# One position table placed and copied, skewed rows read from DRAM

**Trace summary.** How to read it: one execution, slowest core, us unless ns; L and a number is a source line. 1 busy time by engine, 2 the same in 40 slices (tenths; PEclk the granted TensorE clock), 3 DMA queues, 4 the chain that set the end, 5 groups by cost and what they waited for, 6 DMA issues and landing times. The chain is left out here.

```text
span 6252.1 us, 121385 instructions
## 1 busy us (share of the span) xinstructions
PE 5853.5 (94%) x37810; PEld 3448.2 (55%) x37810; DVE 4373.6 (70%) x8484; ACT 3276.0 (52%) x6740; POOL 4323.8 (69%) x1447
## 2 busy tenths in 40 slices
PE   1888888699999999999999999999999999986899
PEld 1666666455555555555555555555555555533566
DVE  1666666587777787777777777777777777736540
ACT  0444444246666666666666666666666666641222
POOL 0333333368888888888888888888888888864453
PEclk9999999889999999999999999999999999997999
DMA  2222222411001101101110110110011000014432
GB/s 46 76 92 90 93 88 92 122 32 33 27 25 36 35 16 36 32 27 25 38 40 18 33 41 21 36 33 27 25 36 35 16 17 17 15 55 129 115 93 46
DMA packets 199805, 297.69 MB, mean 48 GB/s; under 512 B 40436, under 2 KB 164614, under 8 KB 196230
## 3 DMA queue, kind: packets, MB, share of 16 engines
q1 hardware_dynamic: 184206, 269.32, 15.2%
q0 software_dynamic: 12432, 19.38, 1.5%
q10 hardware_dynamic: 2664, 2.62, 0.2%
HBM read 166.35 MB, written 124.51 MB: 47 GB/s over the span
## 5 line engine op out<-in xcount | busy, mean ns | idle before, releaser
L1274 DVE TENSOR_REDUCE tops<-ps_m 128x1 f32<-128x448 f32 (+1 forms) x5600 | 3120.0, 617 | 906.6 <-PE ps_m L1177 856.9
L1250 ACT ACTIVATE prob<-ps_s 128x448 f32<-128x448 f32 (+1 forms) x5600 | 2613.3, 548 | 1749.5 <-PE ps_s L1113 1710.4
L1083 POOL TENSOR_TENSOR tile_sum<-prob 128x1792 f32<-128x1792 f32 x448 | 1803.0, 4025 | 658.3 <-ACT prob L1250 658.1
L1113 PE MATMUL ps_s<-queries,keys 97*128 97x448 f32 (+1 forms) x5600 | 2197.3, 397 | 13.7 <-ACT prob L1250 7.6
L1177 PE MATMUL ps_m<-keys,queries 96*128 96x448 f32 (+1 forms) x5600 | 2090.5, 380 | 35.9 <-DMA keys<-k_parts 20.6
L1083 POOL TENSOR_TENSOR tile_sum<-tile_sum,prob 128x1792 f32<-128x1792 f32 x448 | 1807.4, 4034 | 31.8
L1113 PEld LDWEIGHTS ps_s<-queries,keys 97*128 97x128 f32 (+1 forms) x5600 | 1041.6, 187 | 1154.6 <-ACT prob L1250 660.4
L1129 PE MATMUL ps_o<-prob,values 128*32 128x448 f32 x11200 | 1342.0, 551 | 3.0 <-ACT prob L1250 1.2
L1177 PEld LDWEIGHTS ps_m<-keys,queries 96*128 96x128 f32 (+1 forms) x5600 | 1061.6, 190 | 241.9 <-DVE tops L1274 85.6
L324 POOL TENSOR_TENSOR logit<-logit,top 112x896 f32<-112x896 f32 x112 | 194.6, 1738 | 462.1 <-DVE top L581 462.1
L1129 PEld LDWEIGHTS ps_o<-prob,values 128*32 128x32 f32 x11200 | 226.5, 108 | 379.4 <-issue 244.3
(11 more groups left out here) (182 smaller groups left out, 4171.2 us busy)
## 6 DMA issues: line engine op xcount, KB each, us to landing
queries<-q_parts SPq DMA_DIRECT2D x288, 160.0 KB, 3.3
keys<-k_parts SPq DMA_DIRECT2D x96, 392.0 KB, 7.2
xT<-in_x SPq DMA_DIRECT2D x56, 224.0 KB, 3.1
hidden<-h SPq DMA_DIRECT2D x28, 448.0 KB, 3.3
q_parts<-hi SPq DMA_DIRECT2D x56, 224.0 KB, 1.9
q_parts<-lo SPq DMA_DIRECT2D x56, 224.0 KB, 1.9
k_parts<-hi SPq DMA_DIRECT2D x56, 224.0 KB, 1.9
k_parts<-lo SPq DMA_DIRECT2D x56, 224.0 KB, 1.9
```

Of the source, the lines that this page charges most:

```text
L1083: nc.gpsimd.tensor_tensor(tile_sum[k % 2][:, :, :], left, prob[:, t % SLOTS, :, :], ALU.add).then_inc(summed, 1)
L1113: mm = nc.tensor.matmul(o[:, 0:CH], keys[x.u][:, j, at:at + k], queries[x.v][:, j, own:own + CH], start=True, stop=not last, skip_group_ch ...
L1250: nc.scalar.activation(prob[0:k, t % SLOTS, j, :], ps_s[0:k, score_bank(x.hm, i), 0:CH], ACT.Exp).then_inc(exp_done, 1)
L1274: nc.vector.tensor_reduce(tops[0:rows, j, r - blocks[0], c:c + 1], ps_m[0:rows, e % MB, 0:CH], AX.X, ALU.max).then_inc(m_used, 1)
```

**Timings so far.**

- time, median of 3 runs: 6252.09 us (6249.62 to 6258.36)
- profiled execution, own time: 6254.11 us
- its span: 6252.1 us
- TensorE (PE) busy: 5853.5 us, 94%
- VectorE, GpSimd, ScalarE busy: 70%, 69%, 52%
- mean granted clock of TensorE: 0.978 of full speed
- first matmul starts: 116.87 us

**Reference program.**

```python
# windows: one 7x7 table by relative position, and masks in the last row and column of windows
wei = wei + pos_emb[rel[..., 0], rel[..., 1]]
wei = wei.at[:, :, -1, :].add(row_mask)      # -inf in the off-diagonal blocks
wei = wei.at[:, :, :, -1].add(col_mask)
...
# full attention: a bias that depends on the clipped distance of two positions, per head
rel_idx = coords[:, None] - coords[None, :] + (Nw - 1)
bias = jnp.transpose(rpb_table[rel_idx], (2, 0, 1))
attn = jax.nn.softmax(attn + bias[None], axis=-1)
```

**Change tried.** Only one of the four tables is filled and placed (16 transfers). Tables 1 and 2 are copied from it in DRAM; two transfers put the masks of the last column into table 2 and two those of the last row into table 1. Table 3 is copied from table 2 and gets the row masks in two transfers. The block of -1e30 in DRAM that masks are read from grows from 28 x 28 to 56 x 56. On ScalarE's queue the edge rows (8 x 255) are first stored to DRAM, and the skewed rows are written from there instead of from eight partitions of SBUF.

```diff
-        neg = sb("neg", [GROUP, 4, GROUP])
+        neg = sb("neg", [GROUP, GROUP])
...
-            sp.dma_start(d.win_bias.rearrange("v p k -> p v k"), neg[:, :, :]).then_inc(filled, 16)
-            sp.dma_start(d.negs, neg[0:28, 0, 0:28]).then_inc(filled, 16)
+            sp.dma_start(d.win_bias[0], neg[:, :]).then_inc(filled, 16)
+            sp.dma_start(d.negs, neg[0:GROUP // 2, 0:GROUP // 2]).then_inc(filled, 16)
             sp.wait_ge(filled, 32)
 
-            n = 0
-            for v in range(4):
-                for r in range(WS):
-                    for p in range(WS):
-                        src = view(d.pos_emb, (WS - 1 - r) * 7 + WS - 1 - p, [[0, 7], [7, WS], [1, WS]])
-                        dst = table(v, (r * HALFROW + p) * GROUP,
-                                    [[WS * GROUP + WS, 7], [HALFROW, WS], [1, WS]])
-                        sp.dma_start(dst, src).then_inc(placed, 16)
-                        n += 16
-            sp.wait_ge(placed, n)
-            half, m = GROUP // 2, 0
-            for v in (1, 3):
...
-            sp.wait_ge(masked, m)
-            for v in (2, 3):
...
-            sp.wait_ge(masked, m)
+            for r in range(WS):
+                for p in range(WS):
+                    src = view(d.pos_emb, (WS - 1 - r) * 7 + WS - 1 - p, [[0, 7], [7, WS], [1, WS]])
+                    dst = table(0, (r * HALFROW + p) * GROUP, [[WS * GROUP + WS, 7], [HALFROW, WS], [1, WS]])
+                    sp.dma_start(dst, src).then_inc(placed, 16)
+            sp.wait_ge(placed, 16 * WS * WS)
+            for v in (1, 2):
+                sp.dma_start(d.win_bias[v], d.win_bias[0]).then_inc(copied, 16)
+            sp.wait_ge(copied, 32)
+
+            def mask_blocks(v, done):
+                half = GROUP // 2
                 for off in (half * GROUP, half):
-                    for part in (0, 28):
...
+                    sp.dma_start(table(v, off, [[GROUP, half], [1, half]]), d.negs).then_inc(done, 16)
+
+            for a, b in ((26, 24), (24, 26)):
+                dst = table(2, a * GROUP + b, [[HALFROW * GROUP, WS], [GROUP, 2], [HALFROW, WS], [1, 2]])
+                sp.dma_start(dst, view(d.negs, 0, [[16, WS], [8, 2], [2, WS], [1, 2]])).then_inc(masked, 16)
+            mask_blocks(1, masked)
+            sp.wait_ge(masked, 64)
+            sp.dma_start(d.win_bias[3], d.win_bias[2]).then_inc(copied_again, 16)
+            sp.wait_ge(copied_again, 16)
+            mask_blocks(3, masked_again)
+            sp.wait_ge(masked_again, 32)
...
+            act.dma_start(d.edge, edge[:, :]).then_inc(edge_out, 16)
+            act.wait_ge(edge_out, 16)
             act.dma_start(view(d.skew, 0, [[128 * 257, NH], [257, 128], [1, 255]]),
-                          edge[:, :].unsqueeze(1).broadcast_to([NH, 128, 255])).then_inc(skewed, 16)
+                          view(d.edge, 0, [[255, NH], [0, 128], [1, 255]])).then_inc(skewed, 16)
...
-    d.negs = scratch("negs", [28, 28])
+    d.negs = scratch("negs", [GROUP // 2, GROUP // 2])
+    d.edge = scratch("edge_rows", [NH, 255])
```

More of the change, by code:

```diff
@@ L76, in setup_tables @@
         corner_lo = sb("corner_lo", [128, NH, 128], F32R)
-        neg_set, filled, placed, masked = sem("neg_set"), sem("filled"), sem("placed"), sem("masked")
+        neg_set, filled, placed, copied, masked, copied_again, masked_again = (
+            sem("neg_set"), sem("filled"), sem("placed"), sem("copied"), sem("masked"), sem("copied_again"),
+            sem("masked_again"))
+        edge_out = sem("edge_out")
         rel_in, edge_zero, edge_set, skewed, corner_in = (
@@ L102, in _ @@
-            sp.wait_ge(placed, n)
-            half, m = GROUP // 2, 0
-            for v in (1, 3):
-                for off in (half * GROUP, half):
-                    for part in (0, 28):
[L107 to L110, removed]
@@ L138, in _ @@
         def _(dve):
-            nc.vector.memset(neg[:, :, :], NEG).then_inc(neg_set, 1)
+            nc.vector.memset(neg[:, :], NEG).then_inc(neg_set, 1)
             nc.vector.memset(edge[:, :], 0.0).then_inc(edge_zero, 1)
```

**Predicted.** SyncE's queue was taken to end the prologue, whose loss the whole kernel bears. First load: 24 + 14 + 6 = 44 us against 100; taking off 57 gave 6252 - 57 = 6195 us, range 6185 to 6209.

**After the run.** The edit saved 1.1% of the run time.

| | before | after |
|---|---|---|
| time, median of the runs | 6250.85 us (6245.91 to 6258.36, 4 runs) | 6183.65 us (6181.47 to 6186.76, 4 runs) |
| profiled execution, own time | 6254.11 us | 6184.10 us |
| its span | 6252.1 us | 6182.4 us |
| first load of the next stage issued | 99.96 us | 35.06 us |
| first matmul | 116.87 us | 49.95 us |

The ratio of the times is 0.9892, with a 95% interval from 0.9875 to 0.9909. The change takes 67.2 us off, 1.1% of the kernel.

A forecast was written before the change was run, and what follows sets the result against it.

The forecast's parts named there:

- the prologue's loss: Table building before the next stage's first load at 99.96 us; whatever time it loses, the whole kernel was said to lose.
- ScalarE's chain: ScalarE's queue in the prologue: skewed rows read at 25.85 us, done some 10 us later, with slack.
- the skew write: ScalarE's writing of the skewed rows, from DRAM after the change: estimated at 9 us, from about 5 to 15 us.
- some four placement issues: On SyncE's queue, some four slow issues, then twelve at 0.76 us; placement was to end near 24 us.
- the sum behind the placements: SyncE's queue from placement's end to the first load: 14 us of copies and masks plus 6 us of landing and barrier.
- landing and barrier: End of the prologue on SyncE's queue, after the last masks: about 6 us, taken to remain after the change.
- The four steps: In a row behind placement: two copies (about 4 us), four masks (4.5), one copy (2.5), two masks (3).
- The feared case: One DMA engine serves the small DRAM source: 143 us of packets, kernel about 6312 us; slower by over 0.2% given 0.02.

**Why the prediction was right about the path and wrong about the size.**

The main cause of the measured gain: SyncE's queue alone fills the time before the next stage's first load, and the change takes 64.9 us out of it (first load at 35.06 us instead of 99.96). The time fell by 67.2 us, to 6183.65 us. Three steps share the 64.9 us, as kernels with parts of the change showed: 33.1 us by copies for 48 of the placements and two of the masks, 16.1 by fewer masks, 15.8 by the skewed rows' new source. The prediction had the first load at 44 us and the kernel at 6195 us, 57 us lower.

- Right: the prologue's loss is the whole kernel's loss. Over the profiles of six kernels the first matmul moved from 116.87 to 49.95 us, while the rest of the span stayed within 6129.5 to 6135.2 us.
- Right: ScalarE's chain isn't the end of the stage. Its last store leaves at 21.27 us, SyncE's last mask at 27.36 us.
- Wrong, and nearly the whole of the miss: the prediction had the skew write slow some four placement issues also when it reads from DRAM, so that the issues would end near 24 us. None was slowed to that degree: the sixteen took 717 to 940 ns each and ended at 15.34 us, 8.7 us earlier. The first load came 8.9 us earlier than predicted. It was the slow source that had held up the issues: with the skewed rows from eight neighbouring partitions five issues took about 4 us each, with the rows from DRAM none did. The prediction spoke of one issue of 4.1 us in the kernel before; it was five of 3.2 to 4.1 us.
- Right by luck in the sum behind the placements: 20 us were predicted (14 for copies and masks, 6 for landing and barrier), and from 15.34 us to the first load it is 19.7. The parts were off and cancelled. SyncE waited 2.8 us for the placements to land, for which the sum had no term. The four steps then took 10.7 us to the end of the last issue, not 14: the first two copies 2.8 instead of 4, four masks 4.4 (4.5 predicted), the third copy 2.0 instead of 2.5, the last two masks 1.5 instead of 3. That last 3 held a landing, 1.4 us, which the 6 us behind it held as well. Those 6 us measured 6.2.
- Most of these 6.2 us is neither a landing nor a transfer. SyncE waited 1.4 us for the last masks and then 4.3 us at line 57, the end of a small block in which VectorE sets the next stage's counts, one semaphore after another. The change leaves it as it was; the kernel before has the same 4.3 us there.

```profile
SPq L57 <- PEq L57: 4.3, 1, 4.3
SPq L103 <- DMA win_bias<-in_pos_emb: 2.8, 1, 2.8
SPq L68 <- DMA win_bias<-negs: 1.4, 1, 1.4
L61 DVEq EVENT_SEMAPHORE  x44: 21/21/21, 30.7 to 34.7; - x44
```

(The first three lines are waits of SyncE's queue in the kernel after: what it waited for, us in total, times, longest. The last is line 61 in that kernel: 44 increments, duration in ns, first and last start in us. By the rows of line 57 the other engines reach it at 30.6 to 30.8 us, VectorE at 34.8, and all go on at 34.9 to 35.0.)

- Right in size by luck, wrong in the reason: the skew write was to last 9 us because its packets, still 0.14 us long, would spread over all sixteen engines. It ran for about 7.5 us (from 5.7 to 13.2), but with the busy share of the sixteen engines at three to six tenths, as one expects of about half the engines and not of all; no row names the engine of a packet. What changed is the time of a packet of 1,020 bytes, 52 ns instead of 140. With the same eight rows in SBUF, but in partitions four apart, the packets took 52 ns as well, so it was the choice of the eight partitions that set the rate, and not SBUF or the number of rows.
- That a slow skew write holds up the other queue was shown: with the tables changed and the skewed rows still from partitions 0 to 7, the sixteen placements took 29.60 us instead of 12.43, and the kernel 6202.39 us. By what mechanism a long packet of one queue delays an issue of the other was not shown; that it isn't the engines' busy share is plain, since this is nearly the same in both cases (41.6% and 38.9%).
- The feared case, that one DMA engine alone serves the small source in DRAM, didn't occur: the write's packets filled 38.9% of sixteen engines' time in the stretch from 4.6 to 13.2 us, where one engine is 6%.
- Left open: between first load and first matmul the kernel after took 14.9 us and the five other kernels 16.2 to 16.9. That is one profile of the kernel after, and no run settles whether those 1.3 to 2.0 us belong to the change.

On the skewed rows two notes bear. The Trainium skill, page "SBUF — State Buffer", section "Door 1: The DMA port swizzle", says that groups of four partitions share a port and gives 27.2 GB/s for one; by that page partitions 0 to 7 lie on two ports, 54 GB/s by an estimate from its figure, and partitions 0, 4, ... 28 on eight. The traces agree: 47 to 56 GB/s in the slices of the write from partitions 0 to 7, and, its ends aside, 150 to 198 GB/s from the eight spread ones. The Trainium skill, page "DMA: Bandwidth & Descriptors", section "Why a DMA increments its semaphore by 16 and not by 1", says that a transfer uses the largest number of engines, up to sixteen, that divides the slowest dimension of both its sides; that dimension is the eight heads with either source, so eight engines by that page. The traces agree in so far as the write's share of sixteen engines stays near half while it runs: 45.6% from DRAM (5.7 to 13.0 us), 51.0% from partitions four apart (5.0 to 11.6 us), 42% from neighbours.

**What to carry to other kernels.**

In a setup stage made of many tiny transfers, count the issues and the waits on the queue that ends last: here an issue's price did not go by its bytes (a placement of 0.4 KB took 0.72 us, a copy of 49 KB 0.58), so a copy of a finished table replaces sixteen issues by one and a landing. Before a broadcast is written from a few partitions, look at which partitions they are; four apart they gave more than three times the rate of neighbours. Count a landing once, either in the step or in what stands behind it.

**What the runs showed of the hardware that was not expected.**

- A queue can be held up by another one although, in the mean over sixteen, more than half of the DMA engines' time is free. With packets of 140 ns on ScalarE's queue, five issues in a row on SyncE took 3.2 to 4.1 us each; with packets of 52 ns they took 0.72 to 0.94 us with the rows from DRAM, and at most 1.16 us with the rows four partitions apart. The busy shares were 42% and 39% (rows from neighbours, rows from DRAM). The data waited too: in the kernel before, from 4 to 16 us, the DMA view has packets of ScalarE's queue alone, though the first placement was issued at 3.86 us. If eight engines carry the write, 42% of sixteen is 84% of those eight, by an estimate from these numbers; but the fast write filled them as much.

```profile
DMA packets 586, 0.60 MB, mean 50 GB/s; under 512 B 0, under 2 KB 586, under 8 KB 586
q10 hardware_dynamic: 586, 0.60, 42.9%
```

- The same 1,020 bytes read 128 times from each of eight neighbouring partitions took 140 ns a packet; from eight partitions four apart, or from 8 KB in DRAM, 52 ns.
- Setting 44 semaphores one by one on VectorE took 4.1 us (30.7 to 34.8), though each increment shows 21 ns, and SyncE's first load stood behind it.
